# Where the last offset is added to the x1 rows: beside the layers or in the update stage

## The chip, the cores and the metric
The kernel runs on one core of a Trainium2 chip (trn2). The metric is the device time of one execution in microseconds. Before the change three runs gave 3257.53, 3257.91 and 3258.27 us, a median of 3257.91 us.

## The reference
A graph network over N = 50000 nodes and E = 12500 edges, with rows of 128 floats:

```
h  = relu(layernorm(x))
x1 = x + message_block(h)                  # the update stage
h  = relu(layernorm(x1)) @ Wemb
for l in 0..2:                             # the layers
    attn = edge attention over (src, dst), segment sums by dst
    h = layernorm(h + attn @ Wo[l] + bo[l]) * ln1_g[l] + ln1_b[l]
    h = layernorm(h + relu(h @ W1[l] + b1[l]) @ W2[l] + b2[l]) * ln2_g[l] + ln2_b[l]
out = x1 + h
```

The offset of the last layer, ln2_b[2], is one row of 128 floats that every row of the result gets. It can be added to h at the very end, or to x1 at any time before the last sum. Both kernels add it to x1.

## The kernel before, in words
A tile is 512 rows: 128 partitions with 4 rows each, 256 KB. There are 98 dense tiles (nodes) and 25 sparse ones (the rows of nodes that edges end in, copied into slots), so 123 tiles in each stage. The engines run the same list of steps v, each with its own offset into the pipeline, and are held together by semaphores alone.

**The update stage** computes x1. Its order (`update_schedule`, L40) is 12 node tiles, then 25 groups of three node tiles and one slot tile, then 11 node tiles. A slot comes with one chunk of 512 edges, whose rows are gathered. VectorE (DVE) makes tile r's x1 rows in `join(v - 6)` (L1685): x_out, L1697, a ring of four buffers. Before it writes one, `join` waits for the store of the tile four before (`n_stored`, L1696). SyncE (SP) stores x_out to `out` (node tiles) or `x1_tab` (slot tiles) in `store_x1(v - 7)` (L518), which waits for `u["result"]`. In the same SP step stand the load of x five tiles ahead (L481) and the store of the embedded rows (`store_h`, L531). GpSimd (POOL) has no arithmetic in this stage. In each step it issues, in this order, `gather_edges` (L773, two indirect DMAs in each of the four steps of a group), `gather_x` (L790, one in each step of a group; its first part waits for `u["result"]` of the tile twelve before), and one `resolve` (L802, 100 lookups in all). The last gather belongs to step 109 or so of 136.

**The layers.** The three layers have 123 tiles each (`schedule`, L50): 23 dense tiles, then 25 groups of three dense tiles and one sparse tile. The work of a chunk of edges is spread over the twelve steps before its sparse tile. POOL's order in a step (L902 to L907) is `gather_rows` (two indirect DMAs in each of the four steps of a chunk), `rescale` (L849), `refit`, `scatter_slots`. In layers 0 and 1 `rescale` is two TENSOR_TENSOR instructions for each tile, n_scaled (L858) and n_res (L867); in layer 2 it is one (L870), and DVE adds the x1 rows (L1971) from n_add, which SP loads.

**The refit.** The 123 tiles of x1 rows in DRAM get the last offset while layers 0 and 1 run, one tile in every other step from step 4 on: SP loads the tile into n_add (`refit_load`, L618), POOL adds c_rows[2] to it in place (`refit`, L873, L879), and SP stores it back (`refit_store`, L628), after a wait for POOL (`refit_made`). The first load of x1 rows for layer 2 waits until all are stored (L644).

Of the kernel before, what the change touches and what calls it, by code (L numbers as in the profile page):

```python
# [24 lines left out]
P = 128  # L25
# [38 lines left out]
def build(nc, x, src, dst, edge_attr, W_msg, b_msg, W_upd, b_upd, gamma, beta, Wemb, Wq, bq, Wk, bk,  # L64
# [28 lines left out]
    with ctx:  # L93
# [69 lines left out]
        def named(k, names):  # L163
# [18 lines left out]
                        "std2", "rstd2", "scaled", "summed", "result", "stats3", "std3", "rstd3", "shift3", "normed3",  # L182
# [7 lines left out]
        refit_made = sem("refit_made")  # L190
        refit_stored = sem("refit_stored")
# [44 lines left out]
        c_rows = sb("c_rows", [P, L, P])  # L236
# [16 lines left out]
        with ExitStack() as update_ctx:  # L253
# [41 lines left out]
            x_out = ring("x_out", 4, wide_shape, update_ctx)  # L295
            x_norm3 = ring("x_norm3", 3, wide_shape, update_ctx)
# [68 lines left out]
        REFIT_AT = 4  # L365
        assert REFIT_AT + 2 * LAST + 8 <= last + LOADS

        def refit_tile(v):

            i, odd = divmod(v - REFIT_AT, 2)  # L370
            return (i,) + (("dense", i) if i < NT else ("sparse", i - NT)) if 0 <= i < LAST and not odd else None

        def refits_before(i, q):

            return 16 * len(range(q, i, ROUND))
# [69 lines left out]
        def adds_before(r, q):  # L445

            return refits_before(LAST, q) + 16 * sum(1 for w in range(q, r, ROUND) if order[w][1] == L - 1)
# [12 lines left out]
        def _(sp):  # L460
# [57 lines left out]
            def store_x1(v):  # L518
                t = u_tile(v)
                if t:  # L520
                    r, kind, n = t
                    sp.wait_ge(u["result"], r + 1)
                    if kind == "slot":
                        target, rows = rows_of(x1_tab, "node", n), flat(x_out[r % 4])
                    elif n == NT - 1:
                        target, rows = ends(n), flat(x_out[r % 4])[0:TAIL, :]
                    else:
                        target, rows = rows_of(out, "node", n), flat(x_out[r % 4])
                    sp.dma_start(target, rows).then_inc(n_stored[r % 4], 16)
# [16 lines left out]
            for v in range(AHEAD):  # L546
                load_x(v)
            sp.wait_ge(dst_col_ready, 1)
# [23 lines left out]
            for l in range(L):  # L572
                weights.append((w2[:, l, :, :], W2[l].rearrange("(c k) f -> k c f", k=P)))
                weights.append((g2_rows[:, l, :], ln2_g[l].partition_broadcast(P)))
                weights.append((c_rows[:, l, :], ln2_b[l].partition_broadcast(P)))
                weights.append((bo_rows[:, l, :], bo[l].partition_broadcast(P)))
# [22 lines left out]
            for v in range(U_STEPS + U_DRAIN):  # L599
                load_x(v + AHEAD)  # L600
                load_places(v)
                share_in(v - 5)
                load_piece(v + 12)
                load_weight(v - weights_at)
                store_x1(v - 7)
                store_h(v - 12)
                if rows_at <= v < rows_at + AHEAD:
                    load_rows(v - rows_at)
# [9 lines left out]
            def refit_load(v):  # L618
                t = refit_tile(v)
                if t:  # L620
                    i, kind, n = t
                    if i >= ROUND:
                        sp.wait_ge(refit_stored, 16 * (i - 2))
                    sp.dma_start(some_of(n_add[i % ROUND], kind, n), x1_rows(kind, n)
                                 ).then_inc(add_loaded[i % ROUND], 16)

            def refit_store(v):
                t = refit_tile(v)  # L628
                if t:
                    i, kind, n = t  # L630
                    sp.wait_ge(refit_made, i + 1)
                    sp.dma_start(x1_rows(kind, n), some_of(n_add[i % ROUND], kind, n)).then_inc(refit_stored, 16)

            def load_x1(v):
                for r in round_pair(v, LOADS):
# [7 lines left out]
                    elif m == 0:  # L643
                        sp.wait_ge(refit_stored, 16 * LAST)  # L644
# [58 lines left out]
            for v in range(STEPS + DRAIN):  # L703
# [13 lines left out]
                refit_load(v)  # L717
                refit_store(v - 4)
# [7 lines left out]
        def _(pool):  # L726
# [84 lines left out]

            resolved, lookups = 0, EC * R
            for v in range(U_STEPS + U_DRAIN):
                for part in range(R):
                    gather_edges(v + 6 - part, part)
                for part in range(R):
                    gather_x(v - part, part)
                while resolved < lookups and resolved < v - 2:
# [54 lines left out]
            def refit(v):  # L873
                t = refit_tile(v)
                if t:
                    i, kind, n = t
                    wait_alone(pool, add_loaded[i % ROUND], refits_before(i + 1, i % ROUND), pool_passed)
                    rows = n_add[i % ROUND][:, :, :]
                    pool.tensor_tensor(out=rows, in0=rows, in1=wide(c_rows[:, L - 1, :]), op=ALU.add  # L879
                                       ).then_inc(refit_made, 1)  # L880

# [20 lines left out]
            for v in range(-5, STEPS + DRAIN):  # L902
# [3 lines left out]
                refit(v - 2)  # L906
# [4 lines left out]
        def _(pe):  # L911
# [175 lines left out]
            def fold_biases(v):  # L1087
                if m_begun.get(v) == FOLD_AT:
                    pe.wait_ge(weights_loaded, 16 * (6 + 4 * L))
# [367 lines left out]
        def _(dve):  # L1457
# [227 lines left out]
            def join(v):  # L1685
                t = u_tile(v)
                if t:
# [6 lines left out]
                    if r >= 4:  # L1694
                        dve.wait_ge(u["normed3"], r - 3)
                        dve.wait_ge(n_stored[r % 4], h_stores(r, r % 4))  # L1696
# [67 lines left out]
            def fold_rows(v):  # L1764
                if m_begun.get(v) != FOLD_AT:
                    return
                dve.wait_ge(weights_loaded, 16 * (6 + 4 * L))
# [244 lines left out]
```

## Time and profile before

| | before |
|---|---|
| median of the runs | 3257.91 us (3257.53 to 3258.27) |
| profiled execution | 3264.12 us |
| its span (first to last instruction) | 3262.4 us |
| TensorE clock granted, mean of the span | 0.967 |
| HBM traffic | 143 GB/s over the span |

The update stage lies between some 245 and 1010 us of the span, layer 0 between 1040 and 1760, layer 1 up to 2500, layer 2 behind that. PE is TensorE's matmul, PEld its weight load, ACT ScalarE. A line such as L879 is a line of the kernel before. "Busy" leaves out waits, semaphore and DMA-issuing instructions of a queue, but counts POOL's indirect DMAs.

### The profile page before, as it was taken

To read this page: it belongs to the slowest core of one execution; us is meant where nothing else is said; L and a number is where in the kernel's file an instruction comes from. 1 tells how busy PE (TensorE), PEld (TensorE's weight loads), DVE (VectorE), ACT (ScalarE), POOL (GpSimd) and SP (SyncE) were. 2 spreads that over 40 slices of the span, in tenths; PEclk is the share of its full clock that TensorE was granted. 3 is DMA by queue.
4 is the path that set the end of the run, shared out by engine and by line. 5 is a ranking of instruction groups with operands and counts; after the bars stand their busy time and mean duration, and the time that the engine had idled before them with its cause. 6 is when DMAs were issued, how large, how long until landed. Compare 5 with 4: busy or idle time off the path is not lost.

```text
span 3262.4 us, 63041 instructions
## 1 busy us (share of the span) xinstructions
PE 2857.9 (88%) x16863; PEld 2083.0 (64%) x16863; DVE 2822.1 (87%) x8061; ACT 2557.8 (78%) x5795; POOL 2288.0 (70%) x1958
## 2 busy tenths in 40 slices
PE   7967777777877999999999999999999999999994
PEld 2325666667766676666667666666667666666663
DVE  8879999999996788888888788888887899999995
ACT  1548898898898788888888887877778888788773
POOL 1665776777402888888877888888876657777754
PEclk9988999999999999999999999999999999999997
DMA  2036565454434555554555454445445554554543
GB/s 93 2 71 153 154 195 172 153 173 152 147 125 145 158 154 151 156 152 146 161 146 186 145 157 148 144 144 151 147 141 152 162 161 128 150 150 139 158 127 103
DMA packets 311446, 469.03 MB, mean 144 GB/s; under 512 B 103188, under 2 KB 108197, under 8 KB 310350
## 3 DMA queue, kind: packets, MB, share of 16 engines
q1 hardware_dynamic: 272718, 400.75, 39.3%
q0 software_dynamic: 38400, 64.48, 7.9%
q8 instruction: 135, 2.21, 0.3%
q14 instruction: 193, 1.58, 0.2%
HBM read 269.87 MB, written 196.53 MB: 143 GB/s over the span
## 4 chain that ended last, share of the span: by engine, by line
POOL 28%; DVE 25%; PE 19%; issue 18%; ACT 8%; DMA 1%; DVEq 0%; POOLq 0%; ACTq 0%; SPq 0%
POOL n_scaled L858 7%; PE ps L1199 6%; POOL src_rows L845 6%; DVE x_bn L343 5%; POOL dst_rows L845 5%; POOL n_res L867 4%; POOL n_add L879 3%; DVE x_sum L1681 3%; DVE n_bn L343 3%; PE ps L1218 3%; PE ps L1217 3%; DVE n_res L1971 2%; POOL sorted_tab L766 2%; DVE x_out L1697 2%; DVE n_norm L1961 2%
## 5 line engine op out<-in xcount | busy, mean ns | idle before, releaser
L1199 PE MATMUL ps<-n_T,w 128*128 128x512 f32 x1476 | 709.0, 603 | 14.3 <-ACT n_relu L1441 12.6
L1418 ACT ACTIVATE n_norm<-n_in,n_sh,n_rs 128x128 f32<-128x128 f32 x1476 | 603.9, 482 | 0.0
L1217 PE MATMUL ps<-w,n_relu 128*128 128x128 f32 x2952 | 570.7, 275 | 0.0
L1218 PE MATMUL ps<-w,n_relu 128*128 128x128 f32 x2952 | 570.7, 275 | 0.0
L1961 DVE TENSOR_SCALAR n_norm<-ps,n_bn,n_rs 128x128 f32<-128x128 f32 x1476 | 504.5, 404 | 13.5
L1217 PEld LDWEIGHTS ps<-w,n_relu 128*128 128x128 f32 x2952 | 445.8, 191 | 106.2 <-issue 106.2
L1199 PEld LDWEIGHTS ps<-n_T,w 128*128 128x128 f32 x1476 | 275.7, 193 | 363.6 <-issue 360.3
L1441 ACT ACTIVATE n_relu<-ps,folded 128x512 f32<-128x512 f32 x738 | 462.1, 677 | 58.2 <-PE ps L1199 57.6
L1218 PEld LDWEIGHTS ps<-w,n_relu 128*128 128x128 f32 x2952 | 448.2, 192 | 0.0
L1216 PE MATMUL ps<-ident,n_T 128*128 128x128 f32 x1476 | 402.3, 273 | 0.0
L343 DVE BATCH_NORM_STATS2 n_bn<-ps 128x6 f32<-128x256 f32 x738 | 279.6, 421 | 137.3 <-PE ps L1218 136.3
L867 POOL TENSOR_TENSOR n_res<-n_scaled,c_rows 128x512 f32<-128x512 f32 x246 | 343.4, 1396 | 68.6 <-POOL n_scaled L858 68.6
L1406 ACT ACTIVATE n_sd<-n_bn,eps 128x4 f32<-128x4 f32 x369 | 109.1, 296 | 352.5 <-DVE n_bn L343 352.1
L845 POOL DMA_INDIRECT src_rows<-h_tab,src_place x300 | 349.3, 1164 | 47.3 <-issue 15.9
L858 POOL TENSOR_TENSOR n_scaled<-n_norm,g_rows 128x512 f32<-128x512 f32 x246 | 316.6, 1287 | 65.0 <-DVE n_norm L1961 61.6
L845 POOL DMA_INDIRECT dst_rows<-h_tab,dst_place x300 | 289.8, 966 | 93.6 <-issue 87.3
L870 POOL TENSOR_TENSOR n_res<-n_norm,g_rows 128x512 f32<-128x512 f32 x123 | 175.0, 1424 | 169.2 <-DVE n_norm L1961 168.6
L1430 ACT ACTIVATE n_T<-ps,folded,vec_cols 128x512 f32<-128x512 f32 x369 | 280.7, 761 | 2.2 <-PE ps L1186 2.0
L343 DVE BATCH_NORM_STATS2 n_bn<-n_in 128x6 f32<-128x256 f32 x738 | 270.1, 407 | 2.7 <-DMA n_in<-h_tab 2.7
L1216 PEld LDWEIGHTS ps<-ident,n_T 128*128 128x128 f32 x1476 | 211.0, 143 | 88.7 <-issue 88.6
L879 POOL TENSOR_TENSOR n_add<-n_add,c_rows 128x512 f32<-128x512 f32 x123 | 164.6, 1338 | 143.2 <-DMA n_add<-out 143.2
L1186 PE MATMUL ps<-ident,n_norm 128*128 128x128 f32 x1476 | 225.4, 276 | 24.2 <-ACT n_norm L1418 23.9
(221 smaller groups left out, 6531.4 us busy)
## 6 DMA issues: line engine op xcount, KB each, us to landing
n_in<-h_tab SPq DMA_DIRECT2D x294, 256.0 KB, 2.9
h_tab<-n_res SPq DMA_DIRECT2D x246, 256.0 KB
n_add<-out SPq DMA_DIRECT2D x194, 256.0 KB, 3.9
h_tab<-h_out SPq DMA_DIRECT2D x123, 256.0 KB, 3.5
x_in<-in_x SPq DMA_DIRECT2D x97, 256.0 KB, 3.0
out<-x_out SPq DMA_DIRECT2D x97, 256.0 KB
out<-n_add SPq DMA_DIRECT2D x97, 256.0 KB
out<-n_res SPq DMA_DIRECT2D x97, 256.0 KB
```

What stands on the lines that cost most here:

```text
L343: ins = dve.bn_stats(out[:, j:j + 2, :].rearrange("p j k -> p (j k)"), rows[:, j:j + 2, :].rearrange("p j f -> p f j"))
L845: pool.indirect_dma_start(out=rows[:, j, :], out_offset=None, in_=tabs[l][:, :], in_offset=bass.IndirectOffsetOnAxis(ap=at, axis=0)).then_ ...
L858: pool.tensor_tensor(out=n_scaled[r % 2][:, :, :], in0=n_norm2[q][:, :, :], in1=wide(g2_rows[:, l, :]), op=ALU.mult).then_inc(f["scaled"], 1)
L867: pool.tensor_tensor(out=n_res[r % (2 * ROUND)][:, :, :], in0=n_scaled[r % 2][:, :, :], in1=wide(c_rows[:, l, :]), op=ALU.add).then_inc(f[ ...
L1199: mm = pe.matmul(bank(1 + k), w1[:, l, k * P:(k + 1) * P], n_T[r % 3][:, :], start=True, stop=True)
L1216: pe.matmul(o, n_T[r % 3][:, c], ident[:, :], start=True, stop=False, is_transpose=True)
L1217: pe.matmul(o, n_relu[r % 3][:, 0, c], w2[:, l, 0, :], start=False, stop=False)
L1218: mm = pe.matmul(o, n_relu[r % 3][:, 1, c], w2[:, l, 1, :], start=False, stop=True)
L1418: ins = act.activation(n_norm[r % 4][:, j, :], n_in[r % 8][:, j, :], ACT.Identity, bias=n_sh[q][:, j:j + 1], scale=n_rs[q][:, j:j + 1])
L1430: act.activation(n_T[r % 3][:, :], bank(0), ACT.Identity, bias=folded[:, l, 5:6], scale=vec_cols[:, g:g + 1]).then_inc(f["turned_copy"], 1)
L1441: ins = act.activation(n_relu[r % 3][:, k, :], bank(1 + k), ACT.Relu, bias=folded[:, l, 3 + k:4 + k])
L1961: ins = dve.tensor_scalar(n_norm2[q][:, j, :], blocks(3 + r % 2)[:, j, :], n_mv2[q][:, j, 0:1], n_rs2[q][:, j:j + 1], ALU.subtract, ALU.mult)
```

## The change
The refit in the layers goes. In the update stage POOL adds the offset to each x_out tile and writes the sum to a new ring of four buffers, x_keep; SP stores x_keep in place of x_out. The offset has a buffer of its own, loaded at the start of the stage.

```diff
-        refit_made = sem("refit_made")
-        refit_stored = sem("refit_stored")
+        offset_loaded = sem("offset_loaded")
...
-        c_rows = sb("c_rows", [P, L, P])
+        c_rows = sb("c_rows", [P, L - 1, P])
...
+            x_keep = ring("x_keep", 4, wide_shape, update_ctx)
+            offset_row = sb("offset_row", [P, P], F32, update_ctx)
...
-            return refits_before(LAST, q) + 16 * sum(1 for w in range(q, r, ROUND) if order[w][1] == L - 1)
+            return 16 * sum(1 for w in range(q, r, ROUND) if order[w][1] == L - 1)
...
             def store_x1(v):
-                    sp.wait_ge(u["result"], r + 1)
+                    sp.wait_ge(u["offset"], r + 1)
                     if kind == "slot":
-                        target, rows = rows_of(x1_tab, "node", n), flat(x_out[r % 4])
+                        target, rows = rows_of(x1_tab, "node", n), flat(x_keep[r % 4])
...
+            sp.dma_start(offset_row[:, :], ln2_b[L - 1].partition_broadcast(P)).then_inc(offset_loaded, 16)
...
-                weights.append((c_rows[:, l, :], ln2_b[l].partition_broadcast(P)))
+                if l < L - 1:
+                    weights.append((c_rows[:, l, :], ln2_b[l].partition_broadcast(P)))
...
-                store_x1(v - 7)
+                store_x1(v - 8)
...
-            def refit_load(v):
...
-            def refit_store(v):
...
-                    elif m == 0:
-                        sp.wait_ge(refit_stored, 16 * LAST)
...
-                refit_load(v)
-                refit_store(v - 4)
...
+            def keep_x1_rows(v):
+                t = u_tile(v)
+                if t:
+                    r, kind, n = t
+                    wait_alone(pool, u["result"], r + 1, pool_passed)
+                    if r == 0:
+                        wait_alone(pool, offset_loaded, 16, pool_passed)
+                    if r >= 4:
+                        wait_alone(pool, n_stored[r % 4], h_stores(r, r % 4), pool_passed)
+                    pool.tensor_tensor(out=x_keep[r % 4][:, :, :], in0=x_out[r % 4][:, :, :],
+                                       in1=wide(offset_row[:, :]), op=ALU.add).then_inc(u["offset"], 1)
...
                 for part in range(R):
                     gather_x(v - part, part)
+                keep_x1_rows(v - 7)
...
-            def refit(v):
...
-                refit(v - 2)
...
                     if r >= 4:
                         dve.wait_ge(u["normed3"], r - 3)
-                        dve.wait_ge(n_stored[r % 4], h_stores(r, r % 4))
+                        dve.wait_ge(u["offset"], r - 3)
```

The counts of weights that PE and DVE wait for go from 6 + 4 L to 5 + 4 L.

## Rows read from the trace of the kernel before
**Rows 1.** The page: costliest groups, POOL's refit add.

```profile
L879 POOL TENSOR_TENSOR n_add<-n_add,c_rows 128x512 f32<-128x512 f32 x123 | 164.6, 1338 | 143.2 <-DMA n_add<-out 143.2
```

**Rows 2.** Windows: stretch, length, busy us by engine, then clock, DMA share, GB/s.

```profile
245.00:870.00 625.00, 484.39 (x3362) 415.81 (x3361) 604.69 (x1885) 548.14 (x1444) 420.86 (x377) 0.94 0.54 164
1050.00:1660.00 610.00, 583.10 (x3389) 419.62 (x3387) 516.20 (x1319) 501.46 (x1051) 534.48 (x452) 0.99 0.52 155
1706.00:1768.00 62.00, 62.00 (x401) 47.99 (x400) 49.25 (x155) 53.77 (x126) 44.74 (x35) 1.00 0.57 178
1775.00:2400.00 625.00, 577.78 (x3348) 420.31 (x3346) 516.25 (x1307) 500.93 (x1043) 550.50 (x446) 0.98 0.49 149
2560.00:3130.00 570.00, 534.48 (x3082) 379.32 (x3081) 525.37 (x1365) 458.62 (x954) 406.01 (x344) 1.00 0.49 146
```

**Rows 3.** The chain's shares, first in 1050 to 1660 us, then in 1775 to 2400.

```profile
by line: issue 17.3%; POOL n_scaled L858 14.4%; POOL src_rows L845 11.3%; POOL n_res L867 11.1%; POOL dst_rows L845 10.7%; POOL n_add L879 6.4%; PE ps L1199 5.9%; PE ps L1218 1.9%; PE ps L1217 1.9%; DVE n_bn L343 1.8%; ACT n_relu L1441 1.7%
...
by line: POOL src_rows L845 20.2%; issue 20.2%; POOL n_scaled L858 20.1%; POOL dst_rows L845 14.9%; POOL n_res L867 11.9%; POOL n_add L879 11.0%; DMA dst_rows<-h_tab,dst_place 1.0%; POOLq L350 0.8%; PE ps L1127 0.1%; PE ps L1129 0.1%
```

**Rows 4.** POOL's groups of instructions in the update stage, 245 to 870 us.

```profile
L798 POOL DMA_INDIRECT x_in<-in_x,dst_x x96 | 110.7, 1153 | 111.7 <-DVE x_out L1697 89.8 <-issue 21.9
...
L786 POOL DMA_INDIRECT m_src<-in_x,src_idx x94 | 88.7, 944 | 28.7 <-issue 28.7
```

**Rows 5.** POOL's waits in the same stretch: us in total, times, longest.

```profile
POOL x_in L798 <- DVE x_out L1697: 89.8, 24, 22.2
```

**Rows 6.** The one source line L1803 over the whole span (one instruction a chunk).

```profile
L1803 DVE TENSOR_TENSOR m_mean<-m_sum,m_share x25: 1039/1053/1086, 321.7 to 936.4; 128x512 f32<-128x512 f32 x25
```

**Rows 7.** Timeline in layer 1, POOL and DVE: start, us, what [idle before].

```profile
2002.21 0.95 POOL L845 DMA_INDIRECT dst_rows<-h_tab,dst_place  x1 [0.31 <-issue]
2003.18 1.29 POOL L858 TENSOR_TENSOR n_scaled<-n_norm,g_rows 128x512 f32<-128x512 f32 x1
...
2004.74 1.27 POOL L867 TENSOR_TENSOR n_res<-n_scaled,c_rows 128x512 f32<-128x512 f32 x1 [0.27 <-POOL n_scaled L858]
...
2004.96 1.07 DVE L1935 SCALAR_TENSOR_TENSOR n_sh<-n_bn,n_rs 128x4 f32<-128x4 f32 x1
2005.95 1.06 DVE L1899 TENSOR_TENSOR e_attn<-e_sum,e_rinv 128x512 f32<-128x512 f32 x1
2005.96 2.05 POOL L879 TENSOR_TENSOR n_add<-n_add,c_rows 128x512 f32<-128x512 f32 x1
...
2008.17 0.98 POOL L845 DMA_INDIRECT src_rows<-h_tab,src_place  x1 [0.15 <-issue]
```

**Rows 8.** Timeline in the update stage, POOL and DVE.

```profile
504.59 0.69 DVE L1697 SCALAR_TENSOR_TENSOR x_out<-x_sum,x_in 128x512 f32<-128x512 f32 x1
...
506.19 0.16 DVE L1656 SCALAR_TENSOR_TENSOR x_sh<-x_bn,x_rs 128x4 f32<-128x4 f32 x1
506.30 1.28 DVE L1792 TENSOR_TENSOR_SCAN m_sum<-same,m_sum,m_val 128x512 f32<-128x512 bf16 x1
506.40 1.93 POOL L808 DMA_INDIRECT src_place<-map_tab,src_idx  x1 [0.31 <-issue]
...
509.67 2.82 DVE L1623 TENSOR_TENSOR same<-dst_piece 128x2560 bf16<-128x2560 int32 x1
509.89 3.42 POOL L786 DMA_INDIRECT m_edge<-in_edge_attr,edge_idx  x1 [0.30 <-issue]
```

**Rows 9.** DVE's groups of instructions in layers 0 and 1, 1020 to 2500 us.

```profile
L1935 DVE SCALAR_TENSOR_TENSOR n_sh<-n_bn,n_rs 128x4 f32<-128x4 f32 x252 | 125.1, 496 | 8.7
L1851 DVE TENSOR_TENSOR_SCAN e_den<-same,e_den,e_exp 128x512 f32<-128x512 bf16 x48 | 103.1, 2147 | 0.0
```

**Rows 10.** DVE's groups of instructions in layer 2, 2560 to 3150 us.

```profile
L1971 DVE TENSOR_TENSOR n_res<-n_res,n_add 128x512 f32<-128x512 f32 x96 | 82.6, 900 | 0.0
...
L1935 DVE SCALAR_TENSOR_TENSOR n_sh<-n_bn,n_rs 128x4 f32<-128x4 f32 x94 | 39.1, 416 | 3.2
```

More of the change, by code:

```diff
@@ L181, in build @@
         u = named("u", ["stats", "std", "rstd", "shift", "normed", "turned", "turned_copy", "based", "proj", "stats2",
-                        "std2", "rstd2", "scaled", "summed", "result", "stats3", "std3", "rstd3", "shift3", "normed3",
+                        "std2", "rstd2", "scaled", "summed", "result", "offset", "stats3", "std3", "rstd3", "shift3", "normed3",
                         "turned3", "turned_copy3", "proj3", "embedded", "stored"])
@@ L364, in build @@
         LOADS, JOINS, STORES, SCATTERS = 12, 13, 14, 18
[L365 to L375, printed above, removed]
         def round_pair(v, offset):
@@ L521, in store_x1 @@
                     r, kind, n = t
-                    sp.wait_ge(u["result"], r + 1)
+                    sp.wait_ge(u["offset"], r + 1)
                     if kind == "slot":
-                        target, rows = rows_of(x1_tab, "node", n), flat(x_out[r % 4])
+                        target, rows = rows_of(x1_tab, "node", n), flat(x_keep[r % 4])
                     elif n == NT - 1:
-                        target, rows = ends(n), flat(x_out[r % 4])[0:TAIL, :]
+                        target, rows = ends(n), flat(x_keep[r % 4])[0:TAIL, :]
                     else:
-                        target, rows = rows_of(out, "node", n), flat(x_out[r % 4])
+                        target, rows = rows_of(out, "node", n), flat(x_keep[r % 4])
                     sp.dma_start(target, rows).then_inc(n_stored[r % 4], 16)
@@ L616, in some_of @@
                 return flat(t)[0:TAIL, :] if kind == "dense" and n == NT - 1 else flat(t)
-            def refit_load(v):
[L619 to L625, printed above, removed]
-            def refit_store(v):
[L628 to L632, printed above, removed]
             def load_x1(v):
@@ L871, in rescale @@
                                            in1=wide(g2_rows[:, l, :]), op=ALU.mult).then_inc(f["scaled"], 1)
-            def refit(v):
[L874 to L880, printed above, removed]
             def scatter_slots(v):
@@ L1088, in fold_biases @@
                 if m_begun.get(v) == FOLD_AT:
-                    pe.wait_ge(weights_loaded, 16 * (6 + 4 * L))
+                    pe.wait_ge(weights_loaded, 16 * (5 + 4 * L))
                     for l in range(L):
@@ L1766, in fold_rows @@
                     return
-                dve.wait_ge(weights_loaded, 16 * (6 + 4 * L))
+                dve.wait_ge(weights_loaded, 16 * (5 + 4 * L))
                 for l in range(L - 1):
```

## The prediction

> **What bounds the kernel now.** I read the windows by stage first, because the page's busy shares mix stages with different limits; then the chain of waits inside the two layers that lose work; then the waits and the timeline of GpSimd (POOL) and VectorE (DVE), the two engines that the change touches.
>
> In the update stage DVE is the bound: 604.69 us busy of 625, 96.8% [rows 2]. POOL is busy 420.86 us there and waits for x_out [rows 4, 5]. One group of the stage (four tiles, one chunk) takes (936.4 - 321.7) / 24 = 25.61 us [rows 6]. POOL's wait in it is (89.8 - 22.2) / 23 = 2.9 us, leaving out the one long wait at the start [rows 5], so POOL needs 22.7 us of the 25.6.
>
> In layers 0 and 1 POOL bounds much of the time. In layer 1 the chain consists of POOL's instructions and its issue gaps almost alone; in layer 0 of POOL's for rather more than half, the rest PE, ACT and DVE [rows 3]. POOL is busy 534.48 of 610 us and 550.50 of 625, and the gaps ahead of its gathers (0.3 us each [rows 7]) fill most of the rest. PE is close behind: 583.10 of 610 (95.6%) and 577.78 of 625 (92.4%), and where POOL has less to do, between the layers, PE is busy for all of 62 us [rows 2].
>
> **What goes from the layers.** 123 adds of 1.338 us, 164.6 us of POOL in all [rows 1], some 82 us a layer. With them go the loads and stores of 123 tiles and SP's waits for them. POOL would then need at most 610 - 82 = 528 us in the first stretch and 625 - 82 = 543 us in the second; PE's 583 and 578 us are more. So PE becomes the limit, and the gain is what PE's idle time allows, not 164.6 us. Upper end: PE reaches 100% as between the layers, which gives 26.9 + 47.2 = 74 us. Lower end: PE only reaches the 95.6% of layer 0, which gives nothing in layer 0 and 625 - 577.78 / 0.956 = 21 us in layer 1. Layer 2, where POOL has 406 of 570 us to do and PE stands at 93.8% [rows 2], warns that no engine need be full; but DVE is at 92% there, against 85% and 83% in layers 0 and 1. I take 98%, nearer to the row without a POOL limit: 610 - 595 = 15 and 625 - 590 = 35, **50 us less**. The transfers saved count as nothing of their own: the DMA engines are busy for half the time [rows 2], and the waits for gathered rows (1.0% of layer 1's chain [rows 3]) are part of PE's idle time already counted.
>
> **What comes to the update stage: POOL.** 123 adds of the same shape, 1.27 us where nothing holds them (n_res [rows 7]). One add between two gathers replaces a gap of 0.30 us by 0.02 + 0.16 (end of dst_rows to n_scaled, end of n_add to src_rows [rows 7]), so it costs 1.15 us clean, 1.22 at the refit's mean. Four make 4.9 us a group: POOL needs 22.7 + 4.9 = 27.6 us against a group of 25.61. POOL alone would already lengthen the stage if DVE stayed as it is.
>
> **What comes to the update stage: DVE.** The trace shows that a DVE instruction with two SBUF operands doesn't run beside a POOL add. n_sh, a [128 x 4] instruction, takes 1.07 us: it starts at 2004.96 inside n_res of POOL, which ends at 2006.01, and ends just behind it. Then n_add starts beside e_attn and takes 2.05 us in place of 1.27 [rows 7]. In the update stage no POOL add runs today, and the same small instruction, x_sh, takes 0.16 us [rows 8]. DVE has x_out, two x_sh a tile and two large ones a chunk of that kind.
>
> The Trainium skill, page "SBUF — State Buffer", section "Who interferes with whom", says that a DVE instruction with two SBUF inputs contends with a GpSimd instruction that reads SBUF, and that the one issued second is blocked fully. Rows 7 agree, 1.07 us against 0.16; it is the rule that speaks against this change. The page also infers that descriptor generation, needing only the write interface, is not held by a tensor_tensor of DVE. Here m_edge took 3.42 us beside the 2.82 us tensor_tensor that builds same, against a mean of 0.944 for m_src [rows 4, 8], so the measurement decides against that. By the page POOL would need some 16 x 1.25 + 4.9 = 25 us a group, the sum below would stay, and rival two would fall away.
>
> How much of this time falls on DVE is not in the trace of before, so I bound it. **Lower end**, layers 0 and 1: n_sh lost 252 x (0.496 - 0.16) = 85 us and e_den 48 x (2.147 - 1.28) = 42 us [rows 8, 9], for 2 x 246 + 123 = 615 instructions of POOL: 0.21 us each, 25 us for 123 adds. **Upper end**, from the timeline: x_out ends at 505.28 and x_sh is due at 506.19 [rows 8]. An add that starts at once runs to 506.55 and holds x_sh for 0.36 us; one that starts 0.27 us late, as n_res behind n_scaled [rows 7], for 0.63. 123 x 0.63 = 77 us. I take layer 2, where DVE, as here, has a large two-operand instruction for each tile: n_res lost 96 x (0.900 - 0.69) = 20 us and n_sh 94 x (0.416 - 0.16) = 24 us [rows 8, 10], over 94 POOL instructions, 0.47 us each. That is **58 us more**, 1.9 us a group: DVE goes to 27.5 us, even with POOL's 27.6. Nothing covers this, since DVE is the bound.
>
> **Waits and queues.** POOL now waits in each step for the result of tile v - 7, and its gathers queue behind that. The last gather of a slot's rows is issued in step r - 2, DVE reads them in step r, and the add ahead of it belongs to an older tile: two to three steps of some 6.4 us (25.61 / 4), about 16 us, can pass before DVE starves. DVE's wait for a free x_out goes from a store to the add of the tile four before, which is as early. SP's store of x1 is one step later and waits for the add; behind it stand the load five tiles ahead and the store of h. I price these at nothing, under cover of those steps; if POOL falls behind by more, rival two begins. The store of the last tile is late by an add, 1.3 us at most; SP waits for it before layer 0's first gathers, which have steps to spare. Layer 2's first load of x1 loses a wait that ended long before it.
>
> **Sum.** 58 - 50 = +8 us. The profiled execution, 3264.1 us (span 3262.4 and 1.7 around it), would be 3272 us; it stands 6.2 us above the median, so the runs would give 3257.9 + 8 = **3266 us**. A difference under 0.2%, 6.5 us, is about what a measurement can't tell from no change.
>
> **Rivals.**
> One, faster: DVE's one-operand instructions cover most adds, and the loss is the 0.21 us of layers 0 and 1: 25 - 50 = -25, 3233 us; with PE at 100% besides, 3209. For it: by far the most of DVE's time in this stage is in instructions with PSUM or one SBUF operand, and x_sh can be missed if the add starts late. Against it: when POOL waits for x_out, each add starts at the same place, 0.9 us ahead of x_sh [rows 8]. It decides where the loss per add is under 0.36 us. Chance 0.30.
>
> Two, slower by more: POOL becomes the bound of the update stage. It decides above some 28.2 us a group, 16 us in 25 groups over DVE's 27.5. With adds halfway between 1.27 and the 2.05 of n_add (1.54 us net), POOL needs 28.9 us: 25 x 3.3 - 16 = 66, and 23 steps without gathers at 0.47, 11: 77 - 50 = +27, 3285 us. For it: gathers of 1.93 and 3.42 us [rows 8]. Chance 0.15.
>
> Three, slower: the layers give little, because PE, ACT and DVE hold each other up as in layer 2: 58 - 21 = +37, 3295 us. Chance 0.10.
>
> **Numbers.** The forecast (0.45) has 3250 to 3282 as its own range: slower 0.25, same 0.16, faster 0.04. Rival one gives faster 0.26, same 0.04; rivals two and three give slower 0.25. Together: faster 0.30, same 0.20, slower 0.50. The bounds reach from 25 - 74 = -49 to 77 - 21 = +56; both ends at once are unlikely, and I keep -28 to +42: 3230 to 3300 us.
>
> **What would show it.** Right: the update stage is some 50 to 65 us longer, x_sh and x_out have means well over 0.16 and 0.69 us, POOL is busy over 90% there; layers 0 and 1 together are 40 to 60 us shorter, with PE near 98% and POOL off the chain. Wrong: x_sh stays at 0.16 us (rival one); DVE waits for gathered rows or for POOL's add (two); PE's share in the layers stays under 96% (three).

## The result and the profile after

| | before | after |
|---|---|---|
| median of the runs, same chip | 3258.09 us (3257.53 to 3259.98) | 3217.43 us (3215.96 to 3219.54) |
| profiled span | 3262.4 us | 3214.2 us |
| TensorE clock granted, mean | 0.967 | 0.973 |
| update stage, first to last x_out | 758.1 us | 787.5 us |
| layer 0, tiles 15 to 115 | 602.3 us | 577.8 us |
| layer 1, the same tiles | 625.3 us | 580.9 us |
| layer 2, the same tiles | 624.7 us | 624.6 us |

The kernel is faster: ratio 0.9872 [0.9859, 0.9885], 40.7 us less. I had forecast 3266 us, so the sign was wrong and the time lies outside my range. The stages, from the starts of x_out and of the first n_norm that VectorE writes for each tile in the two profiles, show one loss and one gain: the update stage is 29 us longer, the two layers are 69 us shorter in these hundred tiles each (76 us from the start of layer 0 to that of layer 2, 1459.3 and 1383.0), and layer 2 is the same. (The profiled execution of before stood 6.0 us above the median of this table and that of the kernel after 1.5 us below its own, so the spans differ by 48 us where the medians differ by 41.)

The windows of the kernel after, same columns as [rows 2]; the last stretch begins 50 us earlier because layer 2 does.

```profile
245.00:870.00 625.00, 467.66 (x3233) 399.58 (x3233) 607.06 (x1820) 531.04 (x1399) 508.38 (x467) 0.94 0.52 158
1050.00:1660.00 610.00, 596.88 (x3497) 433.31 (x3498) 539.28 (x1360) 518.14 (x1101) 506.20 (x406) 0.99 0.39 115
1775.00:2400.00 625.00, 612.89 (x3622) 446.99 (x3621) 562.24 (x1413) 532.12 (x1123) 521.42 (x415) 1.00 0.38 114
2510.00:3080.00 570.00, 535.84 (x3082) 379.68 (x3082) 525.37 (x1368) 458.00 (x957) 406.24 (x344) 1.00 0.50 147
```

In the two stretches in the layers PE is busy for 97.8% and 98.1%, where it was 95.6% and 92.4% [rows 2]. The chain of waits in 1150 to 1650 us of the kernel after has no POOL line among its large ones, where before POOL's lines made 54% of 1050 to 1660 us [rows 3]:

```profile
by line: issue 14.4%; PE ps L1174 13.4%; PE ps L1193 7.0%; PE ps L1192 7.0%; ACT n_norm L1393 6.7%; DVE n_bn L344 6.4%; ACT n_relu L1416 5.3%; DVE n_norm L1936 4.7%; PE ps L1191 3.4%; PE ps L1161 3.3%; ACT L1344 2.8%; DVE e_attn L1874 2.6%;
```

In the update stage DVE is full as before (97.1%), waits for nothing that the profile shows, and does less in the same 625 us. The one source line that marks a group, against [rows 6]:

```profile
L1778 DVE TENSOR_TENSOR m_mean<-m_sum,m_share x25: 1024/1037/1089, 330.2 to 962.0; 128x512 f32<-128x512 f32 x25
```

(962.0 - 330.2) / 24 = 26.3 us a group, in place of 25.61. Next POOL's groups of instructions in 245 to 870 us of the kernel after (busy us and mean ns of one; then the idle time before them):

```profile
L793 POOL TENSOR_TENSOR x_keep<-x_out,offset_row 128x512 f32<-128x512 f32 x94 | 120.4, 1281 | 19.8 <-DVE x_out L1672 18.3
L770 POOL DMA_INDIRECT x_in<-in_x,dst_x x91 | 97.1, 1068 | 33.4 <-issue 26.2 <-DVE x_out L1672 7.2
```

POOL waits 31.6 us for x_out in the whole stretch (18.3 and 7.2 in these rows, 6.1 before m_edge; 12.4 of it in one wait), where it waited 89.8 us [rows 4, 5]: in the groups it now has next to nothing to spare. Three of DVE's groups in the same stretch, and the last two of them in the kernel before:

```profile
L1672 DVE SCALAR_TENSOR_TENSOR x_out<-x_sum,x_in 128x512 f32<-128x512 f32 x95 | 66.5, 699 | 3.2
L1631 DVE SCALAR_TENSOR_TENSOR x_sh<-x_bn,x_rs 128x4 f32<-128x4 f32 x188 | 46.3, 246 | 6.5
L1735 DVE TENSOR_SCALAR m_norm<-m_src,m_bn,m_rs 128x128 f32<-128x128 f32 x89 | 31.1, 414 | 0.8
```

```profile
L1656 DVE SCALAR_TENSOR_TENSOR x_sh<-x_bn,x_rs 128x4 f32<-128x4 f32 x194 | 31.6, 163 | 6.7
L1760 DVE TENSOR_SCALAR m_norm<-m_src,m_bn,m_rs 128x128 f32<-128x128 f32 x92 | 25.7, 355 | 0.8
```

x_out kept its 0.69 us. x_sh rose from 0.163 us to a mean of 0.246, 188 x 0.083 = 15.6 us in this stretch; m_norm rose from 355 ns to 414. A tile has two x_sh, one for x_in and one for x_out. The timeline of the kernel after shows a group where an add misses the one and hits the other, and a tile at the end of the stage:

```profile
504.89 0.69 DVE L1672 SCALAR_TENSOR_TENSOR x_out<-x_sum,x_in 128x512 f32<-128x512 f32 x1
...
506.49 0.16 DVE L1631 SCALAR_TENSOR_TENSOR x_sh<-x_bn,x_rs 128x4 f32<-128x4 f32 x1
...
508.00 1.29 POOL L793 TENSOR_TENSOR x_keep<-x_out,offset_row 128x512 f32<-128x512 f32 x1
...
508.69 0.62 DVE L1631 SCALAR_TENSOR_TENSOR x_sh<-x_bn,x_rs 128x4 f32<-128x4 f32 x1
...
983.71 0.69 DVE L1672 SCALAR_TENSOR_TENSOR x_out<-x_sum,x_in 128x512 f32<-128x512 f32 x1
984.67 1.27 POOL L793 TENSOR_TENSOR x_keep<-x_out,offset_row 128x512 f32<-128x512 f32 x1 [4.47 <-DVE x_out L1672]
985.31 0.65 DVE L1631 SCALAR_TENSOR_TENSOR x_sh<-x_bn,x_rs 128x4 f32<-128x4 f32 x1
```

In the group x_out ends at 505.58 and the add starts at 508.00, 2.4 us later: behind two gathers, and past the x_sh that is due at 506.49. At the end of the stage (984 us), where there are no gathers, the add starts 0.27 us behind x_out and x_sh, due inside it, ends just behind it. The 0.62 and 0.65 us beside 0.16 are the hold that [rows 7] showed on n_sh.

### The profile page after: what moved, and what is told of

Read it like the earlier page. It is cut to its first block, busy times and chain, and to the rows that moved or that the text cites. A ratio compares the mean times of both kernels' runs of the same rounds, so it can differ in the third digit from the quotient of the medians.

```text
span 3214.2 us, 62915 instructions
## 1 busy us (share of the span) xinstructions
PE 2840.8 (88%) x16863; PEld 2076.6 (65%) x16863; DVE 2871.0 (89%) x8061; ACT 2548.3 (79%) x5795; POOL 2296.8 (71%) x1958
## 4 chain that ended last, share of the span: by engine, by line
PE 31%; DVE 30%; ACT 18%; issue 17%; POOL 3%; DMA 1%; DVEq 0%; ACTq 0%; POOLq 0%; SPq 0%
PE ps L1174 10%; DVE n_bn L344 5%; DVE x_bn L344 5%; PE ps L1193 5%; PE ps L1192 5%; ACT n_norm L1393 4%; DVE n_norm L1936 3%; DVE x_sum L1656 3%; ACT n_relu L1416 3%; ACT x_norm L1258 2%; ACT x_norm L1298 2%; PE ps L1161 2%; DVE n_res L1946 2%; PE ps L1191 2%; POOL sorted_tab L738 2%
## 5 line engine op out<-in xcount | busy, mean ns | idle before, releaser
L1174 PE MATMUL ps<-n_T,w 128*128 128x512 f32 x1476 | 700.1, 597 | 11.2 <-ACT n_relu L1416 9.6
L852 POOL TENSOR_TENSOR n_res<-n_scaled,c_rows 128x512 f32<-128x512 f32 x246 | 382.5, 1555 | 68.6 <-POOL n_scaled L843 68.6
L1910 DVE SCALAR_TENSOR_TENSOR n_sh<-n_bn,n_rs 128x4 f32<-128x4 f32 x369 | 253.0, 686 | 12.7
L793 POOL TENSOR_TENSOR x_keep<-x_out,offset_row 128x512 f32<-128x512 f32 x123 | 157.3, 1279 | 123.2 <-DVE x_out L1672 121.5
```

The costliest lines, as they stand in the source:

```text
L852: pool.tensor_tensor(out=n_res[r % (2 * ROUND)][:, :, :], in0=n_scaled[r % 2][:, :, :], in1=wide(c_rows[:, l, :]), op=ALU.add).then_inc(f[ ...
L1174: mm = pe.matmul(bank(1 + k), w1[:, l, k * P:(k + 1) * P], n_T[r % 3][:, :], start=True, stop=True)
```

## The experiments

The theory after this comparison: a POOL add costs DVE time only where it reads SBUF while x_sh (or a like instruction) is due, and how far POOL's queue is behind sets where that is; the layers gain because POOL's time leaves them and PE becomes their limit. Rivals: the gain is the refit's 63 MB of transfers; the cost is POOL's time or a new wait and not the hold; POOL still slows the layers of the kernel after. Unless it says otherwise, an edit is to the kernel after; `...` marks lines left out. Ratios are to the kernel before. The medians of the kernel before that stand beside the experiments lie between 3255.9 and 3263.3 us, so a difference of some 7 us to the kernel after says nothing by itself.

**1. Only the layers' part** (e1_no_add).

```diff
...
-                store_x1(v - 8)
+                store_x1(v - 7)
...
-                keep_x1_rows(v - 7)
...
```
x_out is stored, as before, with the waits of before.

> The refit is gone from the layers, and no add is made in the update stage either (x_out is stored as before; the result lacks the last offset). This is the layers' part of the change alone. Theory A (two separate parts: the layers lose some 76 us, the update stage gains some 29 us because VectorE's two-operand instructions are held by GpSimd's add): 3217 - 29 = 3188 us, within 6; first to last x_out back to 758 us from 788; the layers' stretches as in the changed kernel. Theory C (the parts depend on each other, for instance because the later start of layer 0 gives it something back): the layers come out more than 6 us different from the changed kernel's.

Measured: 3186.81 us, ratio 0.9787 [0.9771, 0.9803], 69 us less than before. The update stage takes 757.6 us as it did before; the layers take 578.0 and 581.1 us as in the kernel after. The gain is the layers' alone, and the whole loss is in the update stage.

**2. POOL's time or the transfers** (e2_transfers_only; edit to the kernel before).

```diff
-                    sp.wait_ge(refit_made, i + 1)
+                    sp.wait_ge(add_loaded[i % ROUND], refits_before(i + 1, i % ROUND))
...
-                refit(v - 2)
```

> The kernel before, with the refit's loads and stores kept in the layers and only GpSimd's add left out (the result lacks the last offset). Theory A (the layers were slow because GpSimd had no time left): nearly all of the layers' 76 us is gained, 3182 to 3197 us, GpSimd off the chain in layers 0 and 1 and PE at 97 to 98% there. Theory B (the 63 MB of transfers and SyncE's waits for them made the layers slow): little is gained, 3235 us or more.

Measured: 3186.56 us, ratio 0.9786 [0.9770, 0.9803]; layers 578.0 and 578.4 us. One window of layer 0 in this kernel and in that of experiment 1:

```profile
1050.00:1650.00 600.00, 590.77 (x3490) 430.64 (x3489) 541.86 (x1357) 512.91 (x1084) 509.90 (x409) 1.00 0.55 161
```

```profile
1050.00:1650.00 600.00, 590.80 (x3486) 430.32 (x3485) 541.79 (x1355) 512.81 (x1083) 509.65 (x408) 1.00 0.39 116
```

The DMA share is 0.55 with the transfers and 0.39 without; every engine's busy time is the same within 0.3 us. The transfers cost nothing; the 123 adds on POOL, with the waits that hang on them, were all of it.

**3. Only the update stage's part** (e3_both; edit to the kernel before: the new add, ring and waits come, the refit stays, so the offset is added twice).

```diff
...
-                store_x1(v - 7)
+                store_x1(v - 8)
...
+                keep_x1_rows(v - 7)
...
-                        dve.wait_ge(n_stored[r % 4], h_stores(r, r % 4))
+                        dve.wait_ge(u["offset"], r - 3)
```

> The kernel before with the update stage of the changed one, the refit kept in the layers (the last offset is added twice). This is the update stage's part alone. Theory A: 3258 + 29 = 3287 us, within 6, the layers' stretches as before. Theory C: another sum, by more than 6 us.

Measured: 3287.46 us, ratio 1.0096 [1.0079, 1.0113], 31.6 us more. Update stage 787.7 us as in the kernel after, layers 602.2 and 621.6 us, near those of before. The two parts add: 31.6 - 69.1 = -37.5, against -40.7 measured for both at once.

**4. Reading or POOL's time** (e4_write_only: six memsets of 128x128 take the place of the add, so x1 itself is left out of the result).

```diff
-                    pool.tensor_tensor(out=x_keep[r % 4][:, :, :], in0=x_out[r % 4][:, :, :],
-                                       in1=wide(offset_row[:, :]), op=ALU.add).then_inc(u["offset"], 1)
+                    for j in range(6):
+                        ins = pool.memset(x_keep[r % 4][:, j, :], 0.0)
+                    ins.then_inc(u["offset"], 1)
```

> The changed kernel with six memsets of 128 x 128 in place of GpSimd's add (x1 is left out of the result: zeros). By the 0.205 us of a 128 x 128 memset in the sort stage they take 1.23 us, about as long as the add, but read nothing from SBUF. Theory A (what holds VectorE is that the add reads SBUF): x_sh is back at 0.16 us everywhere, first to last x_out 758 to 764 us, some 3190 us in all. Theory B (GpSimd's queue is full, whatever it does): the groups stay at 26.3 us each and the whole at 3205 us or more.

Measured: 3190.49 us, ratio 0.9797 [0.9780, 0.9813]; update stage 761.2 us. The one source line of x_sh over the span (least, median, greatest ns), in this kernel and in the kernel after:

```profile
L1632 DVE SCALAR_TENSOR_TENSOR x_sh<-x_bn,x_rs x246: 161/163/167, 229.1 to 1010.1; 128x4 f32<-128x4 f32 x123
```

```profile
L1631 DVE SCALAR_TENSOR_TENSOR x_sh<-x_bn,x_rs x246: 161/164/1532, 230.2 to 1037.3; 128x4 f32<-128x4 f32 x123
```

The six memsets take 6 x 0.221 = 1.33 us of POOL, as much as the add, and the waits and queues are the same. Of the 30 us only 3.6 stay. So nearly all of the loss is neither POOL's time nor a wait: it is the add's reading of SBUF. The Trainium skill, page "SBUF — State Buffer", section "Who interferes with whom", says that a VectorE instruction with two SBUF inputs contends with a GpSimd instruction that reads SBUF and not with one that only writes; the 167 ns agree.

m_norm, a tensor_scalar of f32, still had a mean of 436 ns in 245 to 870 us, against 355 ns before; its 92 were busy for 28.9 us in place of 25.7, about what stays. The same section says that tensor_scalar can enter a mode that takes both shared ports and then contends with GpSimd at large, which would fit; no run here shows the mode itself.

**5. Place the add behind x_sh** (e5_behind_x_sh; a wait more).

```diff
                     wait_alone(pool, u["result"], r + 1, pool_passed)
+                    if r + 5 < U_STEPS:
+                        wait_alone(pool, u["shift"], r + 6, pool_passed)
```

> The changed kernel with one more wait ahead of GpSimd's add: for x_sh of the tile five further on, the two-operand instruction that VectorE comes to 0.9 us behind x_out. Theory A (it matters where the add falls): where GpSimd has time to spare (the 12 tiles ahead of the groups and the 13 behind them) the adds now start 0.3 us behind x_out and hold x_sh, 8.3 and 4.1 us in all; behind x_sh they hold nothing there, and in the groups, where GpSimd is 1.8 to 3.4 us behind anyway, nothing changes: 3205 to 3212 us. Theory B (every add costs VectorE the same wherever it falls): 3214 to 3220 us.

Measured: 3214.46 us, ratio 0.9856 [0.9840, 0.9873], which can't be told from the kernel after. In the profile the last 13 tiles go from 67.8 us back to the 63.6 of before, the first 12 don't gain (81.6 us, before 72.8), and the groups hardly do (637.4 for 638.6). DVE's group x_sh in 966 to 1036 us, in this kernel and in the kernel after:

```profile
L1633 DVE SCALAR_TENSOR_TENSOR x_sh<-x_bn,x_rs 128x4 f32<-128x4 f32 x24 | 4.4, 183 | 0.8
```

```profile
L1631 DVE SCALAR_TENSOR_TENSOR x_sh<-x_bn,x_rs 128x4 f32<-128x4 f32 x23 | 8.7, 377 | 0.8
```

At the end of the stage the later place is worth the whole loss there, as theory A has it; the time as a whole lies in theory B's range. In the groups POOL was behind x_sh already. For the first tiles my expectation was wrong: POOL issues the first chunks' gathers there, so the median of the first twelve adds starts 3.3 us behind x_out in both kernels, and the new wait has long been met. Most of these adds meet the other x_sh; both together lose 8.3 us there in the kernel after and 7.2 in this one. One case in the kernel after:

```profile
293.77 0.69 DVE L1672 SCALAR_TENSOR_TENSOR x_out<-x_sum,x_in 128x512 f32<-128x512 f32 x1
...
297.57 1.53 DVE L1631 SCALAR_TENSOR_TENSOR x_sh<-x_bn,x_rs 128x4 f32<-128x4 f32 x1
297.80 1.27 POOL L793 TENSOR_TENSOR x_keep<-x_out,offset_row 128x512 f32<-128x512 f32 x1
```

**6. Give POOL slack in the groups** (e6_lookups_late: the lookups move to the second half of the stage, so POOL has less to do in the first half).

```diff
-                while resolved < lookups and resolved < v - 2:
+                while resolved < lookups and resolved < 2 * (v - 60):
```

> The changed kernel with the 100 lookups of src_place put off to step 60 of the update stage and then made two a step. In the groups ahead of that GpSimd has some 5 us a group less to do. Theory A (the adds' place decides): GpSimd catches up, its adds start 0.3 us behind x_out and hold x_sh by 0.4 to 0.5 us each, so the groups in the first half get longer, 27 us or more instead of 26.3, although GpSimd does less. Theory B (GpSimd's full queue makes the groups longer): they get shorter, 25.6 to 25.9 us. The second half, with two lookups a step, is GpSimd's in both, and the whole is no comparison.

Measured, in a single run: 3287.4 us, 70 us more than the kernel after. In the first half a group takes 27.7 us (30.5 with the instruction that builds `same`), in the kernel after 25.6 (29.5), in the kernel before 25.1 (27.9). The window 330 to 600 us of this kernel and of the kernel after:

```profile
330.00:600.00 270.00, 200.29 (x1336) 174.67 (x1336) 262.76 (x741) 218.35 (x572) 171.74 (x153) 0.91 0.50 158
```

```profile
330.00:600.00 270.00, 207.89 (x1438) 179.34 (x1437) 262.24 (x792) 234.26 (x616) 223.01 (x206) 0.94 0.54 169
```

DVE's group x_sh in it, in this kernel:

```profile
L1631 DVE SCALAR_TENSOR_TENSOR x_sh<-x_bn,x_rs 128x4 f32<-128x4 f32 x76 | 37.4, 493 | 2.6
```

POOL's wait for x_out in it, in this kernel (us in total, times, longest):

```profile
POOL x_keep L793 <- DVE x_out L1672: 36.6, 20, 2.4
```

POOL did 51 us less in this window (44.4 of it the lookups, the rest because the window holds fewer tiles) and the groups became longer. With time to spare POOL waits for x_out and starts 20 of the window's adds 0.3 us behind it; each of these holds an x_sh by 0.50 us (0.66 for 0.16), 9.9 us in all. The larger part of what x_sh lost, 15.1 of 25.1 us, I had not expected. It lies in nine x_sh, about one a group, of 1.78 to 1.90 us, where the add starts 1.4 to 1.5 us behind x_out and half a microsecond behind the start of x_sh:

```profile
521.82 0.69 DVE L1672 SCALAR_TENSOR_TENSOR x_out<-x_sum,x_in 128x512 f32<-128x512 f32 x1
...
523.42 1.82 DVE L1631 SCALAR_TENSOR_TENSOR x_sh<-x_bn,x_rs 128x4 f32<-128x4 f32 x1
523.93 1.29 POOL L793 TENSOR_TENSOR x_keep<-x_out,offset_row 128x512 f32<-128x512 f32 x1
```

In the kernel after and in every run here whose add does not wait for x_sh, a held x_sh ends 0.01 to 0.03 us behind the add. It is held even when it starts up to 0.59 us ahead of the add's recorded start; from 0.84 us ahead it is free. Why the add holds DVE before it starts by the profile, whose POOL spans are rough, no run shows. The loss per add, (27.7 - 25.1) / 4 = 0.65 us, is the mean over adds that cost 0.50, 1.7 and nothing. This is the experiment that settles the place: the adds and DVE's work are the same, and with the lookups gone from these groups POOL's distance behind x_out differs.

**7. One POOL instruction a tile in the layers** (e7_one_op: the offsets of layers 0 and 1 are left out).

```diff
-                        pool.tensor_tensor(out=n_scaled[r % 2][:, :, :], in0=n_norm2[q][:, :, :],
-                                           in1=wide(g2_rows[:, l, :]), op=ALU.mult).then_inc(f["scaled"], 1)
...
-                        pool.tensor_tensor(out=n_res[r % (2 * ROUND)][:, :, :], in0=n_scaled[r % 2][:, :, :],
-                                           in1=wide(c_rows[:, l, :]), op=ALU.add).then_inc(f["joined"], 1)
+                        pool.tensor_tensor(out=n_res[r % (2 * ROUND)][:, :, :], in0=n_norm2[q][:, :, :],
+                                           in1=wide(g2_rows[:, l, :]), op=ALU.mult).then_inc(f["scaled"], 1)
...
```

> The changed kernel with one GpSimd instruction instead of two for each tile of layers 0 and 1 (the offsets of these two layers are left out of the result). Theory A (without the refit PE is the limit of the layers, GpSimd has room): at most 8 us less than the changed kernel, 3209 to 3218 us, PE at 98% or more. Theory D (GpSimd is still the limit, only later): 246 adds of 1.27 us less give 30 us or more, 3187 us or below.

Measured: 3183.81 us, ratio 0.9762 [0.9746, 0.9779], 34 us less than the kernel after: far more than my theory allowed, since POOL is busy for only 429 of 500 us in the kernel after and hardly on its chain. One window of layer 0, in this kernel and in the kernel after:

```profile
1150.00:1650.00 500.00, 499.96 (x2983) 365.92 (x2982) 418.28 (x1163) 442.66 (x919) 283.38 (x260) 1.00 0.40 118
```

```profile
1150.00:1650.00 500.00, 492.29 (x2896) 357.67 (x2895) 458.69 (x1134) 426.34 (x896) 429.18 (x341) 1.00 0.39 115
```

DVE's group n_sh in that window, in this kernel and in the kernel after:

```profile
L1910 DVE SCALAR_TENSOR_TENSOR n_sh<-n_bn,n_rs 128x4 f32<-128x4 f32 x87 | 21.6, 248 | 3.0
```

```profile
L1910 DVE SCALAR_TENSOR_TENSOR n_sh<-n_bn,n_rs 128x4 f32<-128x4 f32 x85 | 76.8, 904 | 2.9
```

PE is busy all the time here, and n_sh has lost most of its hold. Two things changed at once, POOL's time and POOL's reading, so the next experiment parts them.

**8. The same POOL time without the reading** (e8_layers_write_only: as 7, with six memsets behind the one instruction).

```diff
...
+                        for j in range(6):
+                            ins = pool.memset(n_scaled[r % 2][:, j, :], 0.0)
+                        ins.then_inc(f["joined"], 1)
```

> The changed kernel with GpSimd's second instruction of each tile in layers 0 and 1 (the add of that layer's offset, left out of the result) replaced by six memsets of 128 x 128, about as long, that read nothing. With that add taken away (e7) the layers went from 23.4 to 22.8 us a group, 33 us in all, although GpSimd was off the chain. Theory E (VectorE's n_sh was held by the adds there too, 0.89 us in place of 0.16, and PE waited for that now and then): the gain stays, 3183 to 3192 us, n_sh near 0.25 us, PE at 99% or more. Theory D (GpSimd's time was still the limit): 3210 to 3220 us, as the changed kernel.

Measured: 3183.12 us, ratio 0.9769 [0.9754, 0.9784], the same as 7. The same window of this kernel, and its n_sh there:

```profile
1150.00:1650.00 500.00, 499.96 (x2975) 365.28 (x2975) 420.08 (x1160) 442.70 (x920) 360.96 (x788) 1.00 0.40 118
```

```profile
L1914 DVE SCALAR_TENSOR_TENSOR n_sh<-n_bn,n_rs 128x4 f32<-128x4 f32 x88 | 23.8, 270 | 3.0
```

POOL has 78 us more to do than in 7 and the layers take 564.6 and 564.6 us, against 564.8 and 564.5. So what the layers of the kernel after still lose, some 13 and 16 us in a hundred tiles, comes from the second instruction's reading of SBUF and not from its clean time. That reading also stretches POOL itself: in the kernel after n_res takes a mean of 1626 ns where 1.27 us is clean, and POOL is busy 68 us longer than here. Whether n_sh or that stretched time costs PE this pair does not part; experiment 11 does. The timeline of the kernel after shows n_sh held once:

```profile
1411.34 1.27 POOL L843 TENSOR_TENSOR n_scaled<-n_norm,g_rows 128x512 f32<-128x512 f32 x1
1411.44 1.21 DVE L1910 SCALAR_TENSOR_TENSOR n_sh<-n_bn,n_rs 128x4 f32<-128x4 f32 x1
```

**9 and 10. Take the second operand away** (e9_one_operand: x_sh and n_sh as four tensor_scalar instructions of 128x1 each; e10_one_operand_layers: n_sh alone).

```diff
-                    dve.scalar_tensor_tensor(sh[q][:, :], bn[q][:, :, 1], -1.0, rs[q][:, :], ALU.mult, ALU.mult
-                                             ).then_inc(u["shift" + key], 1)
+                    for j in range(R):
+                        ins = dve.tensor_scalar(sh[q][:, j:j + 1], bn[q][:, j, 1:2], rs[q][:, j:j + 1], -1.0,
+                                                ALU.mult, ALU.mult)
+                    ins.then_inc(u["shift" + key], 1)
```

> The changed kernel, complete, with x_sh and n_sh (one instruction of 128 x 4 with two SBUF tensors each) as four instructions of 128 x 1 with one SBUF tensor and a scalar operand. If such an instruction is not held by GpSimd's add, the update stage's 26 us of held x_sh and the layers' hold of n_sh go, against three more small instructions of some 0.06 to 0.1 us each, two or three times a tile: theory E gives 3175 to 3205 us. If they are held all the same, or each costs 0.16 us as x_sh alone does: 3230 us or more, since VectorE bounds the update stage and layer 2.

> As e9, but only n_sh in the layers is made of four instructions; the update stage is the changed kernel's. Theory E: layers 0 and 1 come near e7's 22.8 us a group, 3185 to 3210 us. If the small instructions are held or too dear: 3217 us or more, the loss in layer 2, where VectorE has least to spare.

Measured: e9 3336.23 us, ratio 1.0242 [1.0228, 1.0256]; e10 3244.27 us, ratio 0.9959 [0.9943, 0.9974]. Both are slower than the kernel after, e9 by 119 us and e10 by 27. The one source line of x_sh in e9, and a piece of its timeline:

```profile
L1632 DVE TENSOR_SCALAR x_sh<-x_bn,x_rs x984: 199/205/218, 229.1 to 1130.0; 128x1 f32<-128x1 f32 x197
```

```profile
604.59 0.58 DVE L1632 TENSOR_SCALAR x_sh<-x_bn,x_rs 128x1 f32<-128x1 f32 x4
605.75 2.20 DVE L1780 TENSOR_TENSOR m_mean<-m_sum,m_share 128x512 f32<-128x512 f32 x1
605.75 1.28 POOL L793 TENSOR_TENSOR x_keep<-x_out,offset_row 128x512 f32<-128x512 f32 x1
```

The hold on this instruction is gone (at most 218 ns), and the cure costs more than the illness: four take 0.58 us in place of 0.16, in every tile, 0.14 for each of the three further ones, where I had allowed 0.06 to 0.1 that no row showed. And m_mean, 1.04 us elsewhere, now meets the add and takes 2.20. In e10 the layers stay at 581.1 and 580.3 us, and layer 2 pays, 651.0 us for 624.6. In layers 0 and 1 the hold moved on to e_sum, 1283 ns in the kernel after (DVE's group in 1250 to 1650 us):

```profile
L1863 DVE TENSOR_TENSOR_SCAN e_sum<-same,e_sum,e_val 128x512 f32<-128x512 bf16 x18 | 37.7, 2096 | 0.0
```

**11. Place both POOL instructions** (e11_both_behind: experiment 5 and, in the layers, a wait of `rescale` for a later tile's n_sh).

```diff
...
                     if l < L - 1:
+                        wait_alone(pool, f["shift"], r + 7, pool_passed)
                         pool.tensor_tensor(out=n_scaled[r % 2][:, :, :], in0=n_norm2[q][:, :, :],
                                            in1=wide(g2_rows[:, l, :]), op=ALU.mult).then_inc(f["scaled"], 1)
```

> A complete kernel: e5, and in layers 0 and 1 GpSimd's first instruction of a tile also waits, for VectorE's n_sh of the tile six further on. In the changed kernel that instruction starts 0.1 us ahead of n_sh and holds it for 1 us in most steps. Theory E (that hold is what keeps the layers at 23.4 us a group in place of 22.8): n_sh falls to 0.2 to 0.4 us and 10 to 30 us are gained, 3185 to 3205 us. Against it: in three steps of four a long two-operand instruction of VectorE follows n_sh at once and holds GpSimd in its turn; if that makes GpSimd the limit again, 3215 us or more.

Measured: 3191.10 us (3186.20 to 3194.69, five runs), ratio 0.9794 [0.9780, 0.9807]. It beats both kernels: 26 us less than the kernel after, 68 us less than before. The window of layer 0 and n_sh in it:

```profile
1150.00:1650.00 500.00, 499.46 (x2976) 365.47 (x2975) 431.93 (x1159) 440.85 (x916) 432.38 (x349) 1.00 0.41 119
```

```profile
L1913 DVE SCALAR_TENSOR_TENSOR n_sh<-n_bn,n_rs 128x4 f32<-128x4 f32 x87 | 37.2, 427 | 3.0
```

POOL does the same work as in the kernel after and is busy as long (432 us for 429), only a little later; n_sh falls from 904 to 427 ns, PE is full, and the layers take 566.5 and 566.3 us, 2 us above experiments 7 and 8.

## Why the prediction was wrong, step by step

**The step that failed** is the price of an add to DVE: "I take layer 2 [...] 0.47 us each", 58 us more. Measured are 29.4 us for 123 adds, 0.24 us each, near the lower end of 0.21 that I gave to rival one; and rival one's condition, under 0.36 us, decided the sign as it said. Why it was half: the price isn't one number. It is 8.3 us / 12 tiles = 0.69 us at the start, 17.0 / 97 = 0.18 in the groups, 4.1 / 13 = 0.32 at the end. Against rival one I had written that "when POOL waits for x_out, each add starts at the same place". But the same forecast had POOL at 27.6 us and DVE at 27.5 us a group, so POOL would hardly wait at all. In the groups the add then starts 1.8 to 3.4 us behind x_out as long as POOL has gathers, past the x_sh that I had it hold; about one add in four meets the other x_sh, for 0.46 us (0.62 for 0.16). Layer 2, from which I took the price, has its adds elsewhere. My upper end was too high as well: the 0.63 us of an add that starts 0.27 us late counts the 0.16 that x_sh takes by itself, and measured are 0.50 there (experiment 6). That experiment 6 gives 0.65 an add in all is luck: 60% of what x_sh loses there comes from x_sh that start ahead of the add, a case that I did not have.

**The second error** has the same direction: the layers gave 69 us (experiment 1), not 50, near my upper end of 74. "I take 98%" was right: 97.8 and 98.1 in those stretches, 98.4 and 98.3 in the hundred tiles. What failed is the numerator: I held PE's busy time fixed. The hundred tiles of layers 0 and 1, before and after:

```profile
1118.10:1720.40 602.30, 576.80 (x3370) 416.26 (x3369) 518.45 (x1316) 497.27 (x1040) 515.80 (x431) 0.99 0.52 153
1835.60:2460.80 625.20, 579.13 (x3364) 422.29 (x3363) 526.06 (x1316) 499.18 (x1038) 538.40 (x431) 0.98 0.49 147
```

```profile
1143.30:1721.20 577.90, 568.71 (x3363) 414.86 (x3363) 526.86 (x1318) 493.15 (x1039) 476.84 (x377) 1.00 0.39 115
1832.70:2413.60 580.90, 570.79 (x3372) 416.32 (x3371) 529.23 (x1317) 495.02 (x1042) 479.16 (x379) 1.00 0.38 114
```

PE's idle time fell from 71.6 us to 19.3, 52 us less and near the 50 that I forecast, and its busy time by 16.4; together 69. What TensorE's clock gave back is enough for the 16 us. In these tiles of the kernel before the granted clock stood at 0.50, the lower of its two levels, in twelve stretches, 13.7 us in layer 0 and 30.7 in layer 1, and PE was busy for 42 us of them; the tiles of the kernel after have none. Each of the twelve falls comes within 1.2 us of the end of a wait of PE, 2.1 to 3.8 us long, for rows that POOL gathers; PE's longest idle time in the tiles of the kernel after is 1.2 us. One fall, as a window and, from the timeline, as the wait beside it:

```profile
1414.34:1421.16 6.82, 5.65 (x13) 3.45 (x14) 4.20 (x10) 3.18 (x7) 5.81 (x6) 0.50 0.37 106
```

```profile
1415.51 1.12 PE L1127 MATMUL ps<-ident,src_rows 128*128 128x128 f32 x4 [3.66 <-DMA dst_rows<-h_tab,dst_place]
```

At full clock the 42 us would have been about 21, an estimate from matmuls of 128x512 that follow each other after 0.85 us there and after 0.43 elsewhere; some matmuls of the kernel after took longer (e_kq with head_sum 642 ns for 594), and how the balance divides stays open. Experiments 7 and 8 show the floor: PE at 100% and 565 us for a hundred tiles.

**The two errors together** make 48 of the 49 us between forecast and result: 58 - 29 = 29 and 69 - 50 = 19. Either alone would have turned the sign: 29 - 50 = -21 and 58 - 69 = -11.

**What held.** POOL, not PE, bounded layers 0 and 1, and its adds were worth less than the 164.6 us they took because PE came next. The transfers were worth nothing (experiment 2). The two-operand hold is nearly all that the add costs (experiment 4), and the new waits and SP's order cost at most the 3.6 us that stay there. DVE still bounds the update stage.

**The rivals.** Rival one happened for the update stage, 29 us for its 25; with the layers near its "PE at 100%" besides, 25 - 74 would have been -49, and -41 was measured. Rival two fell: POOL got nearly full, but a group takes 26.3 us, under the 27.6 that I had POOL need, and DVE never waits for POOL. POOL needs less than I added up because its indirect DMAs became shorter: one of each of the four kinds takes 4.16 us for 4.48, 1.2 us less in a group. Rival three fell with the 98%.

## What to carry to other kernels

Where an operation can hold another engine, price it by where it will start once the change is in, not by where it would start today: the slack that fixes its place is often what the change uses up. When the bound of a stage leaves, the busy time of the next engine may shrink with it, so take its floor from a stretch where it runs full, not from a stretch where it waits. And when an engine off the chain reads SBUF, look at the small two-operand instructions of VectorE beside it: one wait that moves the reader behind them was worth some 20 to 23 us here (experiment 11 against 5, by ratios and by medians), while rewriting them cost up to 119.

## What the runs showed that I had not expected

- Less work on POOL made the groups longer: 51 us less in 270 us of the span, and a group went from 25.6 to 27.7 us (experiment 6).
- A POOL add holds a two-operand instruction that starts up to 0.59 us ahead of the add's own recorded start (experiment 6).
- An engine that is hardly on the chain can still cost time: in the layers of the kernel after, POOL's reading held a 0.16 us instruction for a mean of 0.90 us and kept PE at 98% (experiments 7, 8 and 11).
- A hold that is taken from one instruction can go to another: e_sum 1283 to 2096 ns in e10, m_mean 1.04 to 2.20 us in e9.
- Four instructions of [128 x 1] take 0.58 us where one of [128 x 4] takes 0.16.
